# Attention to routing: weight stores awaited in the next stage, the last weight split shared by two engines, and start-up work of routing in another order

**Profiler page.** One profiled execution on the slowest core, in us unless ns is written; L12 is line 12 of the kernel. 1 busy time (PEld: TensorE's weight loads), 2 busy tenths in 40 slices (PEclk: granted clock), 3 DMA queues, 4 the chain that ended last, 5 costly groups with the idle time before them and its releaser, 6 DMA issues.

```text
span 779.7 us, 18458 instructions
## 1 busy us (share of the span) xinstructions
PE 713.2 (91%) x5438; PEld 676.9 (87%) x5439; DVE 440.9 (57%) x1047; ACT 331.9 (43%) x640; POOL 407.9 (52%) x480
## 2 busy tenths in 40 slices
PE   5899999999948888489999999999999999999993
PEld 4899898998926666389999999999999999999993
DVE  3675756756636999735445455455454454454551
ACT  2673755747515677332323323323323223233230
POOL 1474565787662443273555546546555555555233
PEclk9999999999969999599999999999999999999997
DMA  7759568497460333224557536665576276273122
GB/s 243 247 174 398 208 264 359 163 333 252 171 271 28 111 110 109 84 75 120 170 156 229 178 55 206 186 176 148 155 246 166 41 237 175 48 229 77 19 29 30
DMA packets 45873, 130.14 MB, mean 167 GB/s; under 512 B 5185, under 2 KB 35521, under 8 KB 41217
## 3 DMA queue, kind: packets, MB, share of 16 engines
q1 hardware_dynamic: 30560, 104.86, 36.3%
q0 software_dynamic: 13904, 19.45, 14.6%
q10 hardware_dynamic: 1360, 5.24, 1.7%
HBM read 186.80 MB, written 47.59 MB: 301 GB/s over the span
## 4 chain that ended last, share of the span: by engine, by line
PE 55%; issue 1%; DMA 0%; POOL 0%; DVE 0%; ACT 0%; POOLq 0%; DVEq 0%
PE ps_h L73 9%; PE ps_h L74 9%; PE ps_h L75 9%; PE ps_y L73 8%; PE ps_y L75 8%; PE ps_y L74 8%; PE ps_x L1596 2%; PE ps_y L1589 1%; DMA out_tok<-y,to_row 0%; POOL out_tok L1471 0%; DVE xtl L1531 0%; DVE yb L1551 0%; DVE y L1558 0%; ACT xth L1496 0%; POOL to_row L1467 0%
## 5 line engine op out<-in xcount | busy, mean ns | idle before, releaser
L1505 ACT ACTIVATE g<-ps_h,bias 128x256 f32<-128x256 f32 x288 | 120.8, 471 | 277.7 <-PE ps_h L75 277.7
L1471 POOL DMA_INDIRECT out_tok<-y,to_row x72 | 126.9, 1763 | 137.7 <-DVE y L1558 117.2
L73 PE MATMUL ps_h<-xth,wbuf 128*128 128x256 f32 x576 | 163.2, 283 | 3.3 <-issue 1.8
L73 PE MATMUL ps_y<-wbuf,gl 128*128 x576 | 164.6, 286 | 0.0
L74 PE MATMUL ps_h<-xtl,wbuf 128*128 128x256 f32 x576 | 163.1, 283 | 0.0
L75 PE MATMUL ps_h<-xth,wbuf 128*128 128x256 f32 x576 | 161.8, 281 | 0.0
L75 PE MATMUL ps_y<-wbuf,gh 128*128 x576 | 161.7, 281 | 0.0
L74 PE MATMUL ps_y<-wbuf,gh 128*128 x576 | 161.7, 281 | 0.0
L73 PEld LDWEIGHTS ps_h<-xth,wbuf 128*128 128x128 f32 x576 | 108.0, 188 | 3.7 <-issue 2.1
L75 PEld LDWEIGHTS ps_h<-xth,wbuf 128*128 128x128 f32 x576 | 109.6, 190 | 0.0
L74 PEld LDWEIGHTS ps_y<-wbuf,gh 128*128 128x128 f32 x576 | 108.8, 189 | 0.0
(11 more groups left out here) (239 smaller groups left out, 1284.9 us busy)
## 6 DMA issues: line engine op xcount, KB each, us to landing
wbuf<-wsplit SPq DMA_DIRECT2D x71, 2048.0 KB, 8.1
wsplit<-wbuf SPq DMA_DIRECT2D x14, 2048.0 KB, 11.9
wraw<-in_w SPq DMA_DIRECT2D x16, 1024.0 KB, 7.9
raw<-in_x_ch ACTq DMA_DIRECT2D x5, 1024.0 KB, 8.8
normed<-x SPq DMA_DIRECT2D x8, 528.0 KB, 3.0
tok<-in_x_tok SPq DMA_DIRECT2D x1, 4096.0 KB, 16.7
out_tok<-tok SPq DMA_DIRECT2D x8, 512.0 KB, 3.7
x_rows<-normed,from_row POOLq DMA_INDIRECT x72, 3.4
```

The source lines that it names most:

```text
L73: eng.matmul(out, ll, rh, start=first, stop=False)
L1471: pool.indirect_dma_start(out=out, out_offset=bass.IndirectOffsetOnAxis(ap=to_row[:, par, s:s + 1], axis=0), in_=y[:, par, s, :], in_offse ...
L1505: last = act.activation(g[:, f, :], ps_h[:, q, f % 2, :], ACT.Gelu_apprx_tanh, bias=bias1[:, bass.ds(e, 1), f:f + 1].rearrange("p a f -> p ...
```

**Starting point.**

| what | value |
|---|---|
| median of three runs (lowest to highest) | 783.26 us (782.2 to 784.7) |
| the profiled execution: its own time, its span | 781.53 us, 779.7 us |
| busy share of TensorE, VectorE, ScalarE, GpSimd | 91%, 57%, 43%, 52% |
| mean granted TensorE clock | 0.969 of full speed |
| TensorE's last work in stage A; first instruction of stage B | about 216 us; 221.18 us |
| VectorE `gl` split of 128x1024 float32 (L1545), mean of one | 1226 ns |

**Task.**

```python
def _L0_conv_ref(x, Wq, bq, Wk, bk, Wv, bv, alpha):      # x: (4, 256, 32, 32), n = 1024
    q = einsum('mc,bcn->bmn', Wq, xf) + bq[None, :, None]          # 32 channels
    k = einsum('mc,bcn->bmn', Wk, xf) + bk[None, :, None]
    v = einsum('oc,bcn->bon', Wv, xf) + bv[None, :, None]
    wmat = softmax(einsum('bmi,bmj->bij', q, k), axis=-1)
    return alpha[0] * einsum('bcj,bij->bci', v, wmat) + x

def _L1_attn_ref(x, proxy):                              # x: (4, 1024, 256), proxy: (16, 256)
    prods = einsum('pd,bsd->bps', proxy, x)
    y = cumsum(prods[..., None] * x[:, None, :, :], axis=2)
    w = softmax(prods / sqrt(16.0), axis=1)
    return einsum('bps,bpsd->bsd', w, y)

def _L1_ffn_ref(hidden_states, gate_w, w1, b1, w2, b2):  # E = 8, TOP_K = 2, 256 -> 1024 -> 256
    top_vals, top_idx = top_k(flat @ gate_w.T, TOP_K)
    top_w = softmax(top_vals, axis=-1)
    combine = sum(one_hot(top_idx, E) * top_w[..., None], axis=1)
    for e in range(E):
        hdn = gelu(flat @ w1[e] + b1[e])
        out = out + combine[:, e:e + 1] * (hdn @ w2[e] + b2[e])

x = _L0_conv_ref(x, ...)
t = _to_tokens(x)
t = t + _L1_attn_ref(_ln_t(t), L1_attn_proxy)
t = t + _L1_ffn_ref(_ln_t(t), ...)
```

**Change tried.** Three parts. (1) SyncE waits for the weight stores to land at the head of stage B, ahead of the first load there, and no more at the end of stage A. (2) In the last image GpSimd makes only the first half of the last low part, and VectorE makes the other half; VectorE does this, and the sums of the proxy weights of two batches, ahead of adding the last tile's output instead of behind it. (3) In stage B, VectorE clears three buffers ahead of its 24 `sem_inc` and the other buffers behind them, `weight_t` ahead of `prod` each time, with a semaphore of its own for ScalarE; GpSimd clears and fills the first chunk's inputs after one `sem_inc`, and does ten others behind the first chunk's preparation.

```diff
--- before.py
+++ after.py
@@ -199,16 +199,17 @@
         raw = keep("raw", [P, 2 * B * XW])
         xraw = raw[:, 0:KT * N].rearrange("p (k n) -> p k n", k=KT)
         xn = raw[:, :].rearrange("p (q b d) -> p q b d", q=2, b=B)
-        stage_a(nc, sem, tok, wbuf, ident, fixed, xraw, wsplit, normed, proxy_t, gate_t,
+        w_out = [[sem(f"w{part + 1}_out{par}") for part in range(2)] for par in range(2)]
+        stage_a(nc, sem, tok, w_out, wbuf, ident, fixed, xraw, wsplit, normed, proxy_t, gate_t,
                 x_ch, x_tok, wqk3, bqk3, wv_t, wv, bv, bv_t, alpha, w1, w2)
         tabs = keep("tabs", [P, 7, PAIRS], I32)
         bias1, bias2 = keep("bias1", [P, E, FT]), keep("bias2", [P, E, C])
         records = keep("records", [P, COLS], I32)
-        stage_b(nc, sem, tok, wbuf, wsplit, ident, fixed, xn, tabs, bias1, bias2, records, normed, b1_t, b2, out)
+        stage_b(nc, sem, tok, w_out, wbuf, wsplit, ident, fixed, xn, tabs, bias1, bias2, records, normed, b1_t, b2, out)
         stage_c(nc, sem, wbuf, ident, tabs, bias1, bias2, records, wsplit, normed, out)
 
 
-def stage_a(nc, sem, tok, wbuf, ident, fixed, xraw, wsplit, normed, proxy_t, gate_t,
+def stage_a(nc, sem, tok, w_out, wbuf, ident, fixed, xraw, wsplit, normed, proxy_t, gate_t,
             x_ch, x_tok, wqk3, bqk3, wv_t, wv, bv, bv_t, alpha, w1, w2):
 
     with ExitStack() as ctx:
@@ -260,7 +261,6 @@
         summed, added = sem("a_summed"), sem("a_added")
         norm_set, zero_ok, padding_out = sem("a_norm_set"), sem("a_zero_row"), sem("a_padding_out")
         w_in, w_hi, w_lo = [sem("a_w1_in"), sem("a_w2_in")], sem("a_w_hi"), sem("a_w_lo")
-        w_out = [[sem(f"a_w{part + 1}_out{par}") for part in range(2)] for par in range(2)]
 
         def images(eng, image):
 
@@ -321,9 +321,6 @@
                     store_first_layer(0)
             wait_apart(sp, w_lo, done((E - 1) * 2))
             store_first_layer(1)
-            for par in range(2):
-                sp.wait_ge(w_out[par][0], 16 * (E // 2 + 1))
-                sp.wait_ge(w_out[par][1], 16 * (E // 2))
 
         @block.gpsimd
         def _(pool):
@@ -366,8 +363,9 @@
                             tok.relative(pool, *BATCHES[2], 2)
                         pool.wait_ge(w_hi, (b * 4 + (par * 2 + part + 1)) * 2)
                         at, n = part * W2AT, W2AT // 2
-                        pool.tensor_tensor(wbuf[:, par, at + n:at + 2 * n], wraw[:, part],
-                                           wbuf[:, par, at:at + n].bitcast(F32), ALU.subtract).then_inc(w_lo, 1)
+                        m = n if more or (par, part) != (1, 1) else n // 2
+                        pool.tensor_tensor(wbuf[:, par, at + n:at + n + m], wraw[:, part, 0:m],
+                                           wbuf[:, par, at:at + m].bitcast(F32), ALU.subtract).then_inc(w_lo, 1)
                         if static and more and (par, part) == (0, 1):
                             tok.products(pool, fixed, *BATCHES[0], 0)
                         if not more and (par, part) == (0, 0):
@@ -545,9 +543,15 @@
                     if not more and it in (3, 5):
                         n = it // 2
                         tok.largest(dve, *BATCHES[n], n)
-                    if not more and it == IT - 1:
-                        for n in (1, 2):
-                            tok.sums_of_weights(dve, *BATCHES[n], n)
+
+                def last_weights(b):
+
+                    for n in (1, 2):
+                        tok.sums_of_weights(dve, *BATCHES[n], n)
+                    n = W2AT // 2
+                    dve.wait_ge(w_hi, (b * 4 + 4) * 2)
+                    dve.tensor_tensor(wbuf[:, 1, WROW - n // 2:WROW], wraw[:, 1, n // 2:n],
+                                      wbuf[:, 1, W2AT + n // 2:W2AT + n].bitcast(F32), ALU.subtract)
 
                 full_v(0)
                 max_tile(0)
@@ -572,6 +576,8 @@
                         wait_apart(dve, tok_in, 16)
                     if more and it == IT - 1:
                         low_qk(b + 1, 1)
+                    if not more and it == IT - 1:
+                        last_weights(b)
                     dve.wait_ge(summed, done(g))
                     mine = tok.t[:, bass.ds(g, 1), :].rearrange("p a c -> p (a c)")
                     dve.scalar_tensor_tensor(out=mine, in0=ps_o[:, h, 0:CW], scalar=scale[:, col], in1=mine,
@@ -694,7 +700,7 @@
             images(pe, image)
 
 
-def stage_b(nc, sem, tok, wbuf, wsplit, ident, fixed, xn, tabs, bias1, bias2, records, normed, b1_t, b2, out):
+def stage_b(nc, sem, tok, w_out, wbuf, wsplit, ident, fixed, xn, tabs, bias1, bias2, records, normed, b1_t, b2, out):
 
 
 
@@ -758,6 +764,7 @@
             return [sem("b_" + n) for n in names.split()]
 
         const0, routing_set, zeroed, second_in, biases_in = sems("const0 routing_set zeroed second_in biases_in")
+        weight_zeroed, = sems("weight_zeroed")
         prep_d, turn_in, turn_mm, turned_d, x1_d = sems("prepared turn_in turn_mm turned x_normed")
         a_mm, state_mm, out_mm, rank_mm, rec_mm = sems("a_mm state_mm out_mm rank_mm rec_mm")
         attn_d, state_d, tok_d, stat2_d, mv2_d, raw_d, mg_d = sems("attn state tok stats2 mean_var2 raw_logit mean_gate")
@@ -793,6 +800,9 @@
 
         @block.sync
         def _(sp):
+            for par in range(2):
+                sp.wait_ge(w_out[par][0], 16 * (E // 2 + 1))
+                sp.wait_ge(w_out[par][1], 16 * (E // 2))
             sp.dma_start(wbuf[:, 1, 0:W2AT].bitcast(F32), wsplit[0, :, 0:W2AT]).then_inc(second_in, 16)
             sp.dma_start(bias1[:, :, :], b1_t).then_inc(biases_in, 16)
             sp.dma_start(bias2[:, :, :].rearrange("p e c -> p (e c)"),
@@ -819,8 +829,11 @@
 
         @block.gpsimd
         def _(pool):
-            for s in (prep_d, turn_in, var2_d, inv2_d, shift2_d, gap2_d, w2_d, hs_d, combined, newly_d, count_d, tile_d):
-                pool.sem_inc(s, CREDIT)
+            pool.sem_inc(turn_in, CREDIT)
+            pool.memset(prod_in[:, :, :], 0.0)
+            pool.memset(weight_in[:, :, :], 0.0).then_inc(const0, 1)
+            pool.sem_inc(prep_d, CREDIT)
+            later_sems = (var2_d, inv2_d, shift2_d, gap2_d, w2_d, hs_d, combined, newly_d, count_d, tile_d)
 
             def prepare(c, par):
 
@@ -899,11 +912,11 @@
                 if exists(i - 1):
                     next_tile(i - 1)
 
-            pool.memset(prod_in[:, :, :], 0.0)
-            pool.memset(weight_in[:, :, :], 0.0).then_inc(const0, 1)
             pool.wait_ge(const0, 1)
             body(-2, 0)
-            pool.wait_ge(zeroed, 4)
+            for s in later_sems:
+                pool.sem_inc(s, CREDIT)
+            pool.wait_ge(zeroed, 3)
             pool.memset(causal[:, :], 1.0).then_inc(const0, 1)
             pool.memset(before[:, :], 1.0).then_inc(const0, 1)
             pool.memset(ones[:, :], 1.0)
@@ -987,10 +1000,10 @@
                 if exists(i - 1):
                     number_lanes(i - 1, 1 - par)
 
-            act.wait_ge(zeroed, 2)
+            act.wait_ge(weight_zeroed, 1)
             evacuate_turned(0, 0)
             first_norm(0, 0)
-            act.wait_ge(zeroed, 4)
+            act.wait_ge(weight_zeroed, 2)
             body(-1, 1)
             tok.exponential(act, *BATCHES[LAST], LAST)
             for i in range(0, 2):
@@ -999,11 +1012,6 @@
 
         @block.vector
         def _(dve):
-            for s in (attn_d, state_d, tok_d, stat2_d, mv2_d, raw_d, mg_d, logit_d, top_d, gap_d, topid_d, topf_d,
-                      hot_d, chose_d, rank_d, den_d, w1_d, hotrank_d, placef_d, placei_d, spoti_d,
-                      spot_d, cell_d, lane_d):
-                dve.sem_inc(s, CREDIT)
-
             def mask(c):
                 dve.wait_ge(a_mm, done(c))
                 dve.tensor_tensor(attn[:, :, :], ps_a[:, :].rearrange("p (b t) -> p b t", b=B),
@@ -1208,11 +1216,15 @@
                 then(dve.scalar_tensor_tensor(out=records[:, 0:CELLS], in0=ps_rec[:, 0:CELLS], scalar=float(P),
                                               in1=empty[:, :], op0=ALU.subtract, op1=ALU.add), 2)
 
+            dve.memset(weight_t[:, 0], 0.0).then_inc(weight_zeroed, 1)
             dve.memset(prod[:, 0], 0.0).then_inc(zeroed, 1)
-            dve.memset(weight_t[:, 0], 0.0).then_inc(zeroed, 1)
             dve.memset(state[:, 0], 0.0).then_inc(zeroed, 1)
-            dve.memset(prod[:, 1], 0.0)
-            dve.memset(weight_t[:, 1], 0.0).then_inc(zeroed, 1)
+            for s in (attn_d, state_d, tok_d, stat2_d, mv2_d, raw_d, mg_d, logit_d, top_d, gap_d, topid_d, topf_d,
+                      hot_d, chose_d, rank_d, den_d, w1_d, hotrank_d, placef_d, placei_d, spoti_d,
+                      spot_d, cell_d, lane_d):
+                dve.sem_inc(s, CREDIT)
+            dve.memset(weight_t[:, 1], 0.0).then_inc(weight_zeroed, 1)
+            dve.memset(prod[:, 1], 0.0).then_inc(zeroed, 1)
             tok.mean_var(dve, *BATCHES[LAST], LAST)
             dve.memset(counts_m[:, :], 0.0)
```

(2 more changed lines are left out.)

**Estimate beforehand.** The prediction took SyncE's wait for the last store, then GpSimd's end, to bound stage A, and GpSimd's chain stage B: 783.3 - 3.3 for the barrier, and a few tenths for the clock, 779.7 us, range 777.0 to 782.5.

**Effect.** Change in run time: -0.47%.

The changed kernel takes 779.12 us (median of 12 runs, 777.36 to 782.01) against 782.82 us (median of 12 runs, 781.69 to 785.64) for the kernel before: a ratio of 0.9953, with a 95% interval of 0.9937 to 0.9969, or 3.7 us less. The forecast was 779.7 us. The profiled execution of the changed kernel took 777.57 us with a span of 775.8 us, against 781.53 and 779.7 us before.

The account below looks back on a forecast made before the run.

Parts of the forecast that it names:

- the barrier: End of stage A: with the store off the path and GpSimd's last low part halved, it opens about 3.3 us earlier.
- the new order: Head of stage B: the third part should give little, since VectorE has the same clearing and 24 increments ahead of GpSimd's tables.
- the clock: First output in stage B, partly at half clock: a shorter idle stretch of TensorE gives a few tenths of a us.
- VectorE's half of the last low part: End of stage A: about 1.23 us by the same size in `gl`, with VectorE ending near 217.3 us.
- relieving GpSimd of 2.3 us: End of stage A: halving GpSimd's last low part takes 2.3 us less, so GpSimd ends near 217.1 us.
- GpSimd's chain set the pace: Stage B: TensorE's second turn at 234.75 us waits for GpSimd, whose tables start at 226.70 us behind VectorE's last clearing.
- the earlier first chunk: Stage B: only the first chunk's evacuation and state come some 2 us sooner, into slack.
- The feared other side: Half clock shifts onto more first outputs and the expert stage's start, 4 us or more, giving 784 us; chance of slower 0.05.
- about 1 us either way: First output in stage B: a shorter idle stretch of TensorE may spare or move its half clock, by this much.

**Why the prediction was right on the total, and wrong on two terms of it.**

The forecast was 779.7 us and faster; measured were 779.12 us, 3.7 us or 0.47% less than before. The place was right: all of the gain lies between VectorE's last reciprocal of the attention and GpSimd's clearing of the causal mask in the routing, a distance that fell from 12.74 to 9.09 us, with 102.83 us before and 102.85 us after from there to the expert stage. But two terms of the sum were mis-sized in opposite ways and made up for each other: 3.3 us for the barrier, nothing for the new order and 0.3 us for the clock were forecast, and 2.2, 1.4 and nothing came. That the total came out is luck. The 3.65 us are three pieces, each measured with the others left out or put back: 1.43 us by the stores, 0.80 us by the shared low part with the earlier sums, and 1.42 us by the new order.

**The main cause: the barrier between the stages opens 2.2 us earlier, since it no longer waits for a DMA.** The forecast said that SyncE, which waited 5.9 us for the last store of split weights, is alone in holding the barrier, and that the wait is free where it now stands. That held. With the wait moved and nothing else changed, the distance fell by 1.43 us (12.74 to 11.31), and no further, since GpSimd ended next, 5.4 us behind the reciprocal. In the changed kernel 1.8 us of that wait were left at the head of the routing stage, and the time from there on did not grow.

**The barrier was to open 3.3 us earlier: it opened 2.2 us earlier.** The failing step was the price of VectorE's half of the last low part, taken as 1.23 us from an operation of the same size that runs elsewhere without GpSimd beside it. It took 2.85 us. Both engines have their inputs in SBUF alone. VectorE's operation was recorded from 214.59 us. GpSimd's half of the same low part, which waits for the same high part, had begun at 214.0 us and ran until about 216.35 us, so a missing input was not what held VectorE. VectorE's operation ended at 217.44 us, 1.1 us behind GpSimd's, which is nearly a whole undisturbed duration. GpSimd's next operations, two small products, then took 1.57 us instead of 0.59 and ended 0.45 us behind VectorE's. So the two took turns. This pushed VectorE's last tile from 2.1 to 3.65 us behind the reciprocal and made VectorE, not GpSimd, the last engine at the barrier (218.39 us). The proof is the same operation moved behind the last tile, when GpSimd's low parts were over: 1.28 us, with GpSimd's products at 0.61 us. Without any sharing the distance was 9.92 us against 9.09 us, so relieving GpSimd of 2.3 us was worth 0.83 us. The sums ahead of the last tile gave nothing by themselves: 9.92 us is what the stores alone and the new order give together (12.74 - 1.43 - 1.41 = 9.90 us).

The Trainium skill, "SBUF — State Buffer", section "Who interferes with whom", says that a VectorE instruction with two SBUF inputs contends with a GpSimd instruction that reads SBUF, through an exclusive lock for which the order of issue decides who waits. The traces agree, with 2.85 us against 1.28 us. The same section exempts a VectorE instruction with at most one SBUF input, outside the 2-port modes, and the traces agree with that too: a subtraction of the same 128x1024 size with one input in PSUM took 1.22 us (210.64 to 211.86 us) in the middle of GpSimd's low parts. As an estimate by this rule from the traces' numbers, the half would end at about 216.35 + 1.23 = 217.6 us; it ended at 217.44 us.

**The new order at the head of the routing was to give little: it gave 1.4 us.** The forecast counted the same five clearings and 24 semaphore increments ahead of the point where GpSimd may start its tables, and so the same time. The failing step was to add them up. The increments take 0.11 us each, 2.64 us together, when nothing runs on the engine: put back ahead of the first clearing, they moved it from 0.09 to 2.73 us behind GpSimd's first instruction of the stage. Behind a clearing they pass while it is still busy. The three clearings that stand ahead of them now last 1.44 us, and only 1.29 us were left between the third and the fourth. With the increments alone put back ahead of the first clearing, the distance was 10.50 us against 9.09 us; with the entire new order undone, GpSimd's part included, it was 10.51 us, so the place of VectorE's increments is all of this gain. With the increments behind all five clearings it was 7.85 us, and the next instruction started 0.07 us behind the last clearing: nearly all of the 2.64 us were hidden. That kernel took 777.15 us.

The Trainium skill, "Perfetto Trace Analysis", section "DVE / Act Engine Instruction (TENSOR_ADD, Activation, etc)", lets the sequencer go on to the next instruction once it has pushed one into the wait queue. The 0.07 us agree with that.

**From the clearing of the causal mask on, GpSimd's chain set the pace**, as the forecast had it. TensorE's second turn (the transposing of the second chunk's proxy inputs) waits for it in both kernels, 8.05 us behind the causal mask before and 8.06 us after. GpSimd's own increments, put behind its first preparation, gave nothing that can be seen, nor did the earlier first chunk.

**The clock term was to give a few tenths and gave none between the two traces.** In both, TensorE ran part of the routing's first output at 1.2 GHz (granted 0.70 on average over 5.6 us), and VectorE added that output 5.73 us behind the second turn. The feared other side, half clock on more of the work at a cost of 4 us or more, did not come either. The size of "about 1 us either way" did show, but not as an effect of this change. With the stores alone moved, and with the increments behind all five clearings, the whole first output was at full clock and was added 4.58 and 4.59 us behind the second turn; with the increments put back ahead of the clearings it took 6.98 us. Part of the gain at full clock went again in a later stretch at half clock. TensorE's idle time ahead of the second turn was 2.28 us both before and with the stores alone moved, so that stretch alone does not decide it; what does stays open.

**What stays open.** Each distance comes from one execution. The distances repeat well: GpSimd ends stage A 4.18 to 4.20 us behind the reciprocal in all four traces that share that stage. The times do not: single executions of one kernel lie up to 4.7 us apart, and the medians do not resolve pieces of 0.4 to 1.4 us. From the first matmul of the expert stage to the end, where no kernel differs, the eight traces took between 449.8 and 452.9 us. With the stores alone moved, the time fell by 2.9 us (interval 2.3 to 4.9 us) where the distance fell by 1.43 us. Of the difference, 0.64 us is the clock in the routing stage of that one trace; the rest has no cause shown. With VectorE's half behind its last tile the time fell by 5.6 us and the distance by 4.05 us, also without a cause shown for the rest.

**What to carry to other kernels.**

Before an operation is moved from GpSimd to VectorE, ask what GpSimd does while it runs: if both read SBUF, and VectorE has two SBUF inputs, they take turns, and the right place for it is where GpSimd has finished. At the head of a stage, put bare semaphore increments behind operations that keep the engine busy, not ahead of them, and a wait for a DMA behind the barrier, ahead of its first real reader. And check a sum that comes out right term by term: here one term was 1.1 us too large and one 1.4 us too small.

**What the runs showed of the hardware that was not expected.**

- A bare semaphore increment of VectorE takes 0.11 us of issue (24 in 2.64 us), and almost none of it shows when the engine is busy with earlier operations (0.07 us left of 2.64 us).
- An operation that is held up by the other engine is recorded with its wait inside its duration: 2.85 us instead of 1.28 us for 128x1024 on VectorE, 1.57 us instead of 0.6 us for two products on GpSimd. No idle time is listed ahead of either, so the profile shows this as slow work and not as a wait.
- The same first output of the routing, ahead of it the same 2.28 us of idle TensorE, was added 5.73 us behind the turn in one execution and 4.58 us in another, whose granted clock was 1.00 over it. Such a difference of 1.15 us is as large as the pieces of this change, so a stretch at half clock is to be looked for before a piece of a time is explained.
